# Graph layer kernel: bulk units of the merged stage moved two turns back, q nearer behind x1, open q rows loaded apart

### What is the reference?

```python
h = relu(layernorm(x))
x = x + relu(segment_sum(edge_weight[:, None] * (h @ W)[src], dst))
h = relu(layernorm(x))
Q, K, V = (h @ Wq), (h @ Wk), (h @ Wv)          # 8 heads of 32
score = (Q[dst] * K[src]).sum per head / sqrt(32) + relu(edge_attr @ W1 + b1) @ W2 + b2
alpha = softmax of score over the edges of one dst
x = x + segment_sum(alpha * V[src], dst) @ Wo + bo
```

### What does the change do?

Bulk units: turn g now loads unit g (behind the turn's other loads in SyncE's queue), GpSimd adds it in slot 3 of turn g, and turn g + 1 stores it. q follows at `LAG` = 11 tiles for the transpose and 12 for the product, in place of 14 and 15; from tile 87 on the products alternate between banks 4 and 0, and the last group's rows go to the lower half of ringC, which needs no wait for the stores of the group before. q groups 0 and 1 are loaded without the open rows as soon as they are stored; the open rows come by a load of 14 rows into partition 127 of ringA. GpSimd gathers four h2 tiles ahead of the open rows. ScalarE runs one small square root at the start, ahead of which its table is loaded.

```diff
+LAG = J + 4
+LAST_Q = T - LAG - 1
+        def q_bank(t):
+            return bank[0 if t > LAST_Q and (t - LAST_Q) % 2 else 4]
+        def q_row(l, j):
+            return C(j if l == G - 1 else J + j)
 # SyncE, a turn
-                if g + 2 < EARLY:
-                    bulk_load(g + 2)
                 if on(-1):
...
+                if 0 <= g < EARLY:
+                    bulk_load(g)
                 if on(1):
                     _, _, lb = behind(1, g, h, b)
                     rows_out(x1r, st_x[1][lb], x1_d, ringB, 1, 1, lb)
-                if 0 <= g + 1 < EARLY:
-                    bulk_store(g + 1)
+                if 0 <= g - 1 < EARLY:
+                    bulk_store(g - 1)
 # SyncE, behind the turns
             bulk_load(EARLY + 1)
+            sp.wait_ge(h1, T)
+            for i in range(2):
+                sp.wait_ge(st_q[i], 32)
+            for a in range(2):
+                q_in(a)
+            for a in range(2):
+                sp.wait_ge(ql[a], 16)
             sp.wait_ge(open_in, 16)
             sp.dma_start(q_d.rearrange("(t p) d -> t p d", p=P)[:, P - 1, :], q_open).then_inc(open_out, 16)
+            sp.wait_ge(open_out, 16)
+            sp.dma_start(ringA[P - 1:P, :].rearrange("o (u d) -> o u d", d=D),
+                         q_d.rearrange("(t p) d -> p t d", p=P)[P - 1:P, 0:2 * J, :]).then_inc(open_to, 16)
             bulk_load(EARLY + 2)
-            sp.wait_ge(open_out, 16)
-            for a in range(2):
-                q_in(a)
 # GpSimd
-                    if j == 3 and 0 <= g + 2 < EARLY:
-                        i, n = bulk_at(g + 2)
-                        if g == -2:
+                    if j == 3 and 0 <= g < EARLY:
+                        i, n = bulk_at(g)
+                        if g == 0:
                             pool.wait_ge(s_mlp, 144)
                         pool.wait_ge(bulk_ld[i], 16 * (n + 1))
-                        add_bo(None, g + 2)
+                        add_bo(None, g)
-                if t == 2:
+                if t == 4:
 # ScalarE
+            act.wait_ge(pdve, 1)
+            nc.scalar.activation(ssum[0:1, 0:1], epsc[0:1, :], ACT.Sqrt)
-                    if j == 1 and on(3):
-                        rows_out(q2, st_q[1], q_d, ringC, l3, 1, 1)
-                    if j == 5 and on(2):
-                        rows_out(q2, st_q[0], q_d, ringC, l2, 0, 1)
+                    if j in (2, 5) and on(2):
+                        rows_out(q2, st_q[j // 3], q_d, ringC, l2, j // 3, 0 if l2 == G - 1 else 1)
+                    t = J * g + j - LAG
+                    if 0 <= t < T:
+                        act.wait_ge(t2, t + 1)
+                        need(act, qp, t - 1)
+                        nc.scalar.copy(hT[t % 2], bank[3][:, 0:D].rearrange("p (c e) -> p c e", c=NC)).then_inc(hT2, 1)
+                    if 0 < t <= T:
+                        copy_q(t - 1)
 # TensorE
+                    need(pe, q2, t if t <= LAST_Q + 1 else t - 1)
+                    t_h = t - LAG
+                    if 0 <= t_h < T:
...
+                    if 0 < t_h <= T:
+                        queries(t_h - 1)
+                        pe.wait_ge(open_to, 16)
```

More of the change, by code:

```diff
@@ L199, in gnn_program @@
         ql, end_in = sem2("q_loaded"), sem2("run_ends_in")
-        s_end, end_out, open_in, open_out = (sem(n) for n in (
-            "run_ends_ready", "run_ends_in_dram", "open_q_in", "open_q_in_dram"))
+        s_end, end_out, open_in, open_out, open_to = (sem(n) for n in (
+            "run_ends_ready", "run_ends_in_dram", "open_q_in", "open_q_in_dram", "open_q_in_ring"))
         same_rdy, qs, qc = (sem(n) for n in ("same_run_ready", "q_spread_in_psum", "q_spread_ready"))
@@ L519, in edges @@
                 l2, _, l2b = behind(2, g, h, b)
-                l3, _, l3b = behind(3, g, h, b)
                 def message(j):
@@ L530, in message, with copy_q @@
                                          scale=wcol[:, t:t + 1]).then_inc(msg_rdy, 1)
-                def copy_q(l, lb, j):
-                    act.wait_ge(qp, J * l + j + 1)
+                def copy_q(t):
+                    l, j = t // J, t % J
+                    act.wait_ge(qp, t + 1)
                     for part, (lo, _) in enumerate(PARTS):
-                        if j == lo:
+                        if j == lo and l < G - 1:
                             need(act, st_q[part], 16 * l)
-                    nc.scalar.copy(C(J + j), bank[4][:, 0:D]).then_inc(q2, 1)
+                    nc.scalar.copy(q_row(l, j), q_bank(t)[:, 0:D]).then_inc(q2, 1)
                 def hidden(half, c):
@@ L582, in edges @@
                     message(j)
-                    if on(2):
-                        u = l2b * J + j
-                        act.wait_ge(t2, J * l2 + j + 1)
-                        need(act, qp, J * l2 + j - 1)
-                        nc.scalar.copy(hT[u % 2], bank[3][:, 0:D].rearrange("p (c e) -> p c e", c=NC)).then_inc(hT2, 1)
-                    if j == 0 and on(3):
-                        copy_q(l3, l3b, J - 1)
-                    if j > 0 and on(2):
-                        copy_q(l2, l2b, j - 1)
+                    t = J * g + j - LAG
[5 more added lines that the diff above has]
+                        copy_q(t - 1)
                     if 1 <= j and on(-1):
@@ L1015, in edges, with queries @@
             def edges(g, h, b, on):
-                l2, _, l2b = behind(2, g, h, b)
-                l3, _, l3b = behind(3, g, h, b)
                 a, _, ab = behind(-1, g, h, b)
-                def queries(g, b, j):
-                    t, v = J * g + j, b * J + j
+                def queries(t):
                     pe.wait_ge(hT2, t + 1)
-                    need(pe, q2, t)
+                    need(pe, q2, t if t <= LAST_Q + 1 else t - 1)
                     for c in range(NC):
-                        ins = mm(bank[4][:, 0:D], hT[v % 2][:, c, :], Wqsb[:, c, :],
+                        ins = mm(q_bank(t)[:, 0:D], hT[t % 2][:, c, :], Wqsb[:, c, :],
                                  start=(c == 0), stop=(c == NC - 1))
@@ L1063, in edges @@
                     u, t = b * J + j, J * g + j
-                    if on(2):
-                        t_h = J * l2 + j
+                    t_h = t - LAG
+                    if 0 <= t_h < T:
                         pe.wait_ge(h2r, t_h + 1)
@@ L1069, in edges @@
                             ins = nc.tensor.transpose(bank[3][:, c * P:(c + 1) * P],
-                                                      B(l2b * J + j)[:, c * P:(c + 1) * P], ident[:, :])
+                                                      B(t_h % (2 * J))[:, c * P:(c + 1) * P], ident[:, :])
                         ins.then_inc(t2, 1)
-                    if j == 0 and on(3):
-                        queries(l3, l3b, J - 1)
-                    if j > 0 and on(2):
-                        queries(l2, l2b, j - 1)
+                    if 0 < t_h <= T:
+                        queries(t_h - 1)
                     if on(0):
```

### What did one profiled run look like?

How to read it: one execution, slowest core, us unless ns; L and a number is a source line. 1 busy time by engine, 2 the same in 40 slices (tenths; PEclk the granted TensorE clock), 3 DMA queues, 4 the chain that set the end, 5 groups by cost and what they waited for, 6 DMA issues and landing times.

```text
span 872.9 us, 13157 instructions
## 1 busy us (share of the span) xinstructions
PE 686.4 (79%) x3704; PEld 532.6 (61%) x3704; DVE 570.7 (65%) x1673; ACT 473.2 (54%) x1385; POOL 503.1 (58%) x432
## 2 busy tenths in 40 slices
PE   1376888999999999856999999999941358888883
PEld 0244665666666677635878888888831246666662
DVE  5278887888888876302676655555578248888883
ACT  0437786788888888622434444444452547555520
POOL 5888888788888851027566666553021105777663
PEclk9997999999999999986999999999975579999998
DMA  7877999999999984836388988979779995556551
GB/s 227 266 259 231 306 318 314 315 343 342 345 347 339 341 271 153 284 110 208 119 284 293 298 280 296 300 254 325 270 214 289 249 348 162 169 191 200 181 174 49
DMA packets 122937, 224.00 MB, mean 257 GB/s; under 512 B 27461, under 2 KB 100800, under 8 KB 112882
## 3 DMA queue, kind: packets, MB, share of 16 engines
q1 hardware_dynamic: 75602, 148.73, 50.9%
q0 software_dynamic: 21280, 48.73, 18.8%
q10 hardware_dynamic: 25984, 25.69, 8.4%
HBM read 133.05 MB, written 102.76 MB: 270 GB/s over the span
## 4 chain that ended last, share of the span: by engine, by line
PE 56%; DVE 16%; DMA 12%; issue 6%; ACT 4%; POOL 3%; ACTq 1%; DVEq 0%; SPq 0%; POOLq 0%
PE bank L1000 48%; DMA q<-ringC 4%; DVE small L984 4%; DMA ringB<-x 3%; PE bank L1115 2%; DVE store L973 2%; ACT ringB L609 2%; PE bank L1096 2%; DVE ringA L964 2%; PE bank L1069 1%; DMA h<-ringB 1%; DVE pz L765 1%; PE bank L1175 1%; POOL ringA L456 1%; DVE small L786 1%
## 5 line engine op out<-in xcount | busy, mean ns | idle before, releaser
L456 POOL DMA_INDIRECT store<-h,slot_gather x98 | 134.5, 1372 | 117.6 <-PE bank L1115 65.9
L1000 PE MATMUL bank<-Wkv_sb,small 128*128 128x256 f32 x784 | 187.1, 382 | 1.7 <-issue 1.7
L1000 PEld LDWEIGHTS bank<-Wkv_sb,small 128*128 128x128 f32 x784 | 150.5, 192 | 22.5 <-issue 2.1
L1000 PE MATMUL bank<-Wo_sb,small 128*128 128x256 f32 x392 | 108.1, 400 | 45.5 <-DVE store L973 45.5
L876 DVE TENSOR_TENSOR work<-bank,msgs 128x256 f32<-128x256 f32 x98 | 41.3, 422 | 133.8 <-PE bank L1000 133.8
L506 POOL DMA_INDIRECT out_x<-store,out_scatter x98 | 97.2, 991 | 52.0 <-issue 36.9
L456 POOL DMA_INDIRECT ringC<-in_x,dst_gather x98 | 92.6, 945 | 44.8 <-issue 25.7
L664 ACT ACTIVATE ringA<-store,scores 128x32 f32<-128x32 f32 x392 | 87.1, 309 | 48.9 <-PE bank L1175 45.8
L1000 PE MATMUL bank<-Wq_sb,small 128*128 128x256 f32 x392 | 104.8, 391 | 8.9 <-ACT ringC L537 8.8
L637 ACT COPY store<-bank 128x256 f32<-128x256 f32 x98 | 36.5, 372 | 134.7 <-PE bank L1000 134.7
L1000 PEld LDWEIGHTS bank<-Wo_sb,small 128*128 128x128 f32 x392 | 68.9, 196 | 61.5 <-DVE small L984 36.0
(11 more groups left out here) (180 smaller groups left out, 1249.6 us busy)
## 6 DMA issues: line engine op xcount, KB each, us to landing
out_x<-bulk SPq DMA_DIRECT2D x32, 1152.0 KB, 10.3
bulk<-in_x SPq DMA_DIRECT2D x28, 1152.0 KB, 8.0
ringA<-q SPq DMA_DIRECT2D x14, 896.0 KB, 7.0
ringB<-x SPq DMA_DIRECT2D x14, 896.0 KB, 5.4
out_x<-ringC SPq DMA_DIRECT2D x9, 1152.0 KB, 9.6
ringC<-in_x SPq DMA_DIRECT2D x7, 1152.0 KB, 8.0
x<-ringB SPq DMA_DIRECT2D x14, 512.0 KB, 3.7
h<-ringB ACTq DMA_DIRECT2D x14, 512.0 KB, 9.3
```

Of the source, the lines that this page charges most:

```text
L456: pool.indirect_dma_start(to, None, table, bass.IndirectOffsetOnAxis(ap=at, axis=0), **more).then_inc(landed, 16)
L1000: return nc.tensor.matmul(o, lhsT, rhs, start=start, stop=stop)
```

### What were the times without the change?

| what | us |
|---|---|
| median of 3 runs | 874.93 (870.81 to 875.78) |
| profiled execution | 874.82 |
| its span, first to last instruction | 872.9 |
| TensorE busy | 686.4 (79%) |
| VectorE busy | 570.7 (65%) |
| GpSimd busy | 503.1 (58%) |
| ScalarE busy | 473.2 (54%) |

### What was expected?

GpSimd was taken to bound 32 to 302 us and TensorE 401 to 638 us. Gains of 13.8 us at the front and 12.5 us in the tail, 26.3 us, taken from 874.82 gave 848.5 us, range 841 to 860.

### Faster or slower?

Change in run time: -2.7%.

The changed kernel takes 848.61 us (median of 4 runs, 847.39 to 855.03) against 874.08 us of the kernel before on the same chip (4 runs, 870.81 to 875.78): ratio 0.9728, 95% interval 0.967 to 0.9785. The forecast was 848.5 in a range of 841 to 860. The sum came out because two terms missed by about five microseconds each, in opposite directions. The profiled execution took 849.2 us, span 847.4.

What follows compares the result with a forecast made beforehand.

Steps and rivals of the forecast that it cites:

- The bound: GpSimd bounds 32 to 302 us; TensorE fills 401 to 638 us, so an earlier start there moves everything behind it.
- Part 1: Bulk additions two turns later: two additions leave GpSimd's queue ahead of turn 0's gathers, saving 13.8 us.
- I carry the 13.8 us through: Merged stage: GpSimd stays the bound to turn 10's end, so the whole front gain of 13.8 us is kept.
- more than that: Rival: stalls on q's stores, 15.1 us in six waits, shrink, giving about 843 us; chance 20%.
- No block from the added turns: Additions 12 and 13 miss VectorE's small instructions in turns 12 and 13: cost 0, at worst 10.2 us.
- Part 2: q eleven tiles behind: after the last x1 row, last q copy at x1 + 20.4, open gather at x1 + 24.5.
- the skipped waits: Behind the last x1 row, q's last group no longer waits for the stores of the group before; no separate size.
- so I add 1.2 us: Tail: a bulk load and early q loads in flight delay the open gather by 1.2 us, to x1 + 24.5.
- Part 3: Open rows by a small load: 1.8 us in place of 7.9 us from load to the second pass's first matmul.
- The q loads didn't end last: Tail: full q loads land at x1 + 19, before the open gather; the contrary rival, 854.5 us, had 8%.
- Part 4: Early activation takes ScalarE's table load out of the first normalization: nothing charged, at most 1 us gained.
- The sum: Whole kernel: 13.8 us at the front plus 12.5 us behind the last x1 row, 26.3 us off 874.82 us.

Runs made afterwards that it cites:

- slots2_loads_last: Changed kernel with GpSimd's bulk additions moved within their turns, open gather ahead of the third h2 gather, bulk loads 14 and 15 behind the small load: 842.94 us.
- open_only: Kernel before with only the small load of the open rows, early loads of q groups 0 and 1, and four h2 gathers ahead: 873.62 us.
- units_only: Kernel before with only the bulk units two turns later: 860.39 us, ratio 0.9856.
- q_only: Kernel before with only q eleven tiles behind x1, two banks for the last tiles, last group in ringC's lower half, q stores in slots 2 and 5: 860.84 us.
- late_loads: Changed kernel with bulk loads 14 and 15 issued only after all h2 stores landed, behind the early q loads: 850.60 us, ratio 0.9736.
- loads_last: Changed kernel with bulk loads 14 and 15 behind the small load of the open rows, and the open gather ahead of the third h2 gather: 846.68 us.
- addition_slot4: Changed kernel with GpSimd's bulk addition behind the fifth pair of gathers in its turn instead of the fourth: 851.9 us, ratio 0.9747.
- before_q_first: Kernel before with ScalarE's first q store of a turn issued ahead of the h2 store instead of behind it: 871.64 us, ratio 0.997.

### Why was the prediction right, point by point?

**The bound.** GpSimd's gathers and additions set the pace of the turns, before and after: right. The second pass carried the shift through, 472.0 us against 471.5: right.

**Part 1, 13.8 us on GpSimd.** Right on GpSimd's own row: the addition in its turn 0 came at 63.84 and comes now at 50.03, 13.8 us sooner; by turn 10 it is 14.7 (289.44 and 274.78). The step that failed is "I carry the 13.8 us through": x1's end moved by 18.4. VectorE and TensorE don't stand at a fixed distance from GpSimd. By turn 10 `pz` stands 19.8 us sooner (273.08 against 292.89), and turn 11's hold gives some 1.5 of that back. The kernel before had lost some 4 us in turn 4 (18.2 - 14.3) by the slip shown above, and the 1.67 and 1.69 us of the earlier trace rows, used in the text only to price a block, were the sign of it. The units alone give the 18.05 us, q alone gives 4.5 us in the same place, and the whole 18.4: in the profiles either part by itself leaves no q wait over 0.3 us ahead of x1's end and keeps the phase. The rival "more than that" named the q waits (15.1 to 1.0 us) and valued them piece by piece at up to 5.1 us; their size was about right, but by the profiles they work through the phase of `pz` and the additions, which the prediction didn't have.

**No block from the added turns.** Right for turns 12 and 13: `pz` 0.17 us at 318.20, `nm` 0.17 us at 328.29, 2.2 us behind the end of addition 13 where 2.1 had been read. Turn 11 had one of 1.88 us, which no step foresaw.

**Part 2.** The last h2 store at x1 + 12.4 and the last q copy (358.50 + 0.37 - 339.29 = 19.6 against 20.4) were right, the skipped waits too. The failed step is the term "so I add 1.2 us" for the loads beside h2's landing: the first h2 gather came at x1 + 23.3 instead of 19.2, 4.1 us more. The loads that go beside it are the change's own: the early q loads, and bulk loads 14 and 15, which now meet the last stores. Taking the bulk loads away brings back 3.4 to 3.9 us at h2 (store to gather 7.5 and 6.95 us) and, once they are behind the small load, the q store's 3.4 us to the open gather. What is left of h2's 10.9 above 5.6 after that (1.6 us in slots2_loads_last) lies beside the early q loads; in open_only they, added to the kernel before, made 9.2 of 5.6. The changed kernel without them was not tried; nearest to it is units_only, where the bulk loads and unit 13's store stand behind x1 without early q loads and the last h2 store (352.25) is gathered 7.95 us later. So either kind of load by itself costs some 1.3 to 3.6 us there, and both together 5.3.

**Part 3.** The gather's 2.7 us and the write's 1.8 us (1.7 measured) were right (368.40, 371.12, 372.82). The q loads didn't end last, but the margin was smaller than read: they were issued from x1 + 6.7 on (345.99) instead of x1 + 11, and took up to 18.5 us to land instead of 7.9, to x1 + 25.9. The small load took 2.6 us until the matmul instead of 1.8. Alone this part is worth nothing measurable, since the group loads have to go early for it and slow the stores.

**Part 4** was not tried alone, nor were the two banks.

**The sum.** The terms written down for the tail add up to 30.9; the 31.2 and the 12.5 us of gain take 0.3 us more, which no row gives. Measured: -18.4 instead of -13.8, and a tail 5.0 us longer than the 31.2 forecast: 25.9 against 26.3 at the second pass's start. The forecast of 848.5 owes its closeness to that.

### What carries over to other kernels?

Where a GpSimd pass over SBUF and VectorE's small SBUF-only instructions share a loop, read where in the turn each such instruction falls: a hold that costs nothing each turn and one that costs 6 us once differ by a margin of 1 to 2 us. Whether a thin margin also widens the run-to-run spread is not settled: it is 847 to 855 us here and 842.6 to 843.2 with the additions moved and the loads late, but 1.4 us in units_only and q_only, whose margins are as thin (1.3 to 1.8 us). Price a transfer that is moved beside another by what both then take, not by either alone: the open gather followed the same q store by 3.4 or by 10.0 us. And a sum that comes out isn't a proof of its terms; compare them one by one.

### What did the runs show of the hardware that was not expected?

A hold by GpSimd lasts beyond its own 5 us: the held instruction's turn took 28 us instead of 22.5, and while the additions go on at GpSimd's pace the lost time is not made up. TensorE's granted clock in the 15 us behind it was 0.77 in late_loads and 0.89 in loads_last, and x1 lost 6.3 and 6.1 us; how much of that is the clock's wasn't separated. The Trainium skill, page "SBUF — State Buffer", section "Who interferes with whom", has the hold itself, as an exclusive lock on the port pair that VectorE and GpSimd share, taken by the one that issues first; the held `pz`, `nm` and `slot_gather` rows agree with a hold to the addition's end. In several rows the order looks the other way, and it is the VectorE instruction that starts first and is held: `nm` of the earlier trace rows (63.29, the addition 63.84; the prediction took that row as agreeing with "whoever starts first"), `slot_gather` above (197.97 and 198.62, held to within 0.05 us of the addition's end), `pz` in loads_last (274.97 and 275.48) and in addition_slot4 (293.33 and 293.40); the starts that a profile gives on GpSimd are rough, so this stays open.

Of ten profiles with the additions where the two kernels have them, five slipped (the kernel before, before_q_first, open_only, late_loads, loads_last) and five did not. That slips also make the slower of the unprofiled runs is argued from their spread, not shown.
